# One PSUM ring of four banks and a four-step order in the first stage of a convolution and spectral-mixing block

**Profiler page.** One profiled execution on the slowest core, in us unless ns is written; L12 is line 12 of the kernel. 1 busy time (PEld: TensorE's weight loads), 2 busy tenths in 40 slices (PEclk: granted clock), 3 DMA queues, 4 the chain that ended last, 5 costly groups with the idle time before them and its releaser, 6 DMA issues. The chain is left out here.

```text
span 1592.6 us, 34784 instructions
## 1 busy us (share of the span) xinstructions
PE 1309.8 (82%) x13633; PEld 906.4 (57%) x13633; DVE 994.5 (62%) x1404; ACT 828.9 (52%) x1455; POOL 502.2 (32%) x441
## 2 busy tenths in 40 slices
PE   1888888888888888846989999999999991967757
PEld 1444444444444444412869899889899880433323
DVE  5287777767767776777647777667777760523324
ACT  0866666666666666225546556556556550222212
POOL 2135555555555555540022232222232232000000
PEclk9999999999999999968989999999999995978878
DMA  6022444444444442743499998889889876988883
GB/s 204 1 81 87 131 131 134 134 134 134 134 134 134 134 134 94 150 148 116 141 294 276 272 271 269 253 252 260 247 265 274 250 220 233 372 324 320 338 338 152
DMA packets 179612, 317.40 MB, mean 199 GB/s; under 512 B 14805, under 2 KB 154423, under 8 KB 162935
## 3 DMA queue, kind: packets, MB, share of 16 engines
q1 hardware_dynamic: 164966, 257.40, 52.0%
q0 software_dynamic: 14592, 59.26, 10.2%
HBM read 162.86 MB, written 153.76 MB: 199 GB/s over the span
## 5 line engine op out<-in xcount | busy, mean ns | idle before, releaser
L969 POOL DMA_DIRECT2D w_scratch<-wf x256 | 151.2, 594 | 454.0 <-ACT y_sb L1147 418.8
L522 PE MATMUL p_conv<-signs_padded,conv_w 128*128 128x448 bf16 x1008 | 232.4, 380 | 23.9 <-DVE x_all L701 23.9
L1028 PE MATMUL ring<-v_mov,m_sta 105*128 105x128 f16 x4096 | 234.1, 219 | 0.5 <-issue 0.5
L1028 PEld LDWEIGHTS ring<-v_mov,m_sta 105*128 105x128 f16 x4096 | 231.5, 98 | 1.0 <-issue 0.6
L551 PE MATMUL p_xt<-u_t,step_masked 98*128 98x512 f32 x256 | 148.8, 712 | 79.5 <-ACT z_sb L603 71.1
L456 POOL TENSOR_TENSOR u_t<-u_t,root 98x1024 f32<-98x1024 f32 x62 | 118.1, 1937 | 291.7 <-DVE root L745 291.7
L1164 DVE COPY hf<-ring 128x512 f32<-128x512 f32 x256 | 168.7, 689 | 27.5 <-PE ring L1028 26.5
L1147 ACT ACTIVATE hf<-ring 128x512 f32<-128x512 f32 x256 | 152.9, 597 | 59.5 <-PE ring L1028 57.6
L522 PEld LDWEIGHTS p_conv<-signs_padded,conv_w 128*128 128x128 bf16 x1008 | 101.8, 103 | 142.4 <-issue 74.5
L1297 PE MATMUL p_out<-w_in,last_masked 128*98 128x512 f32 x256 | 142.9, 643 | 23.8 <-DMA w_in<-w_scratch 23.8
L1353 ACT ACTIVATE out_sb<-p_turn 128x392 f32<-128x392 f32 x128 | 62.6, 498 | 191.7 <-PE p_turn L1309 177.4
(11 more groups left out here) (133 smaller groups left out, 1986.5 us busy)
## 6 DMA issues: line engine op xcount, KB each, us to landing
z_in<-z_scratch SPq DMA_DIRECT2D x32, 1076.5 KB, 8.3
z_scratch<-z_sb SPq DMA_DIRECT2D x16, 2048.0 KB, 8.9
y_scratch<-y_sb SPq DMA_DIRECT2D x32, 1024.0 KB, 9.0
yt<-y_scratch SPq DMA_DIRECT2D x64, 512.0 KB, 6.4
w_scratch<-wf POOLq DMA_DIRECT2D x256, 128.0 KB, 5.3
w_in<-w_scratch SPq DMA_DIRECT2D x8, 4096.0 KB, 14.9
x_all<-in_x SPq DMA_DIRECT2D x16, 1568.0 KB, 7.5
x_scratch<-x_t SPq DMA_DIRECT2D x16, 1568.0 KB
```

What stands on the lines that cost most here:

```text
L522: mm = nc.tensor.matmul(p_conv[:, g % 2, 0:CW], keep["conv_w"][:, t, :], pad[q % 2][:, rows, t % 3:t % 3 + WID], start=(t == 0), stop=(t = ...
L969: nc.gpsimd.dma_start(w_units[u, h, s, c], wf[64 * c:64 * c + 64, 2 * h + s].rearrange("p (g n) -> p g n", n=256)).then_inc(w_stored, 16)
L1028: mm = nc.tensor.matmul(bank[:, 2 * NF * i:2 * NF * i + 2 * NF], m_sta[:, 2 * e + 1 - n:2 * e + 3 - n, :].rearrange("k b d -> k (b d)"), v ...
```

**Timings so far.**

| | us |
|---|---|
| runs, median (lowest to highest of 3) | 1603.73 (1602.16 to 1607.21) |
| profiled execution, its own time | 1594.29 |
| its span in the trace | 1592.6 |
| TensorE / VectorE / ScalarE / GpSimd busy over the span | 1309.8 / 994.5 / 828.9 / 502.2 |

**Task.**

```python
x = x + _L0_conv_ref(_ln_c(x), ...)          # sign -> conv3x3 -> batchnorm, + residual
t = _to_tokens(x)
t = t + _L0_ffn_ref(_ln_t(t), ...)           # FFT filters over the tokens
x = _from_tokens(t, x)
def _ln_c(v, eps=1e-06):
    m = jnp.mean(v, axis=1, keepdims=True)
    s = jnp.var(v, axis=1, keepdims=True)
    return (v - m) / jnp.sqrt(s + eps)
```

**Change tried.** It touches only the first stage, and removes or adds no arithmetic.

- PSUM: the banks of p_cen and p_xt become one ring of four banks. Every chunk of turn_x, step1 and center gets a number (`at`) in the order in which ScalarE is done with it, and its bank is that number modulo four. One semaphore, `freed`, counts what ScalarE has read; it replaces cen_saved, sign_done, xt_squared and z_saved. A chunk waits for the one four numbers before it.
- TensorE: four steps, each with two convolutions (the last with one), two turn_x chunks and two step1 chunks; then four centers, then the eight turn_r with the three centers left behind numbers 0, 2 and 4.
- ScalarE: in each of the four steps two copies with their squares, then two z copies; the two square2 behind z in steps 2 and 3; then signs, with the square root behind the fourth; add_bias last of all.
- VectorE: residuals two by two, with the last ahead of the second sums1; both sums2 behind all residuals.
- The convolution keeps its 128 x 128 weights, and its shape is unchanged.

```diff
@@ -52,6 +52,9 @@
 CROWS = 8
 NCONV = HGT // CROWS
 CW = CROWS * WID
+NSTEP = 4
+NCEN = NCONV
+RING1 = 4
 ACH = 4
 NTOK = NA // ACH
...
-        p_cen = own.enter_context(nc.psum_tensor("p_cen", [128, 2, 512], F32))
+        ring = own.enter_context(nc.psum_tensor("ring_norm", [128, RING1, 512], F32))
         p_conv = own.enter_context(nc.psum_tensor("p_conv", [128, 2, 512], F32))
-        p_xt = own.enter_context(nc.psum_tensor("p_xt", [128, 2, 512], F32))
         p_rt = own.enter_context(nc.psum_tensor("p_rt", [128, 2, 512], F32))
 
...
+
+        at, count = {}, 0
+        for it in TURNS:
+            for j in range(4):
+                for c in (2 * j, 2 * j + 1):
+                    if there(it + 1):
+                        at["x", it + 1, c], count = count, count + 1
+                for c in (2 * j, 2 * j + 1):
+                    if there(it - 2):
+                        at["z", it - 2, c], count = count, count + 1
+            for c in range(NCEN):
+                if there(it + 2):
+                    at["cen", it + 2, c], count = count, count + 1
+
+        def bank_of(*chunk):
+            return ring[:, at[chunk] % RING1, :]
+
+        def until(*chunk):
+
+            return at[chunk] + 1
...
-                    sp.wait_ge(z_saved, NTOK * (it - 2) + NTOK)
+                    sp.wait_ge(freed, until("z", it - 2, NTOK - 1))
...
+            def bank_free(*chunk):
+
+                if at[chunk] >= RING1:
+                    pe.wait_ge(freed, at[chunk] - RING1 + 1)
+
...
-                if g >= 2:
-                    pe.wait_ge(sign_done, g - 1)
-                nc.tensor.matmul(p_cen[:, g % 2, 0:CW], keep["center"][:], x_of(q)[:, CW * c:CW * c + CW],
+                bank_free("cen", q, c)
...
                 if c == 0:
-                    pe.wait_ge(cen_saved, NCONV * q + NCONV)
-                if c < 2 and there(q - 4):
-                    pe.wait_ge(z_saved, NTOK * (q - 4) + NTOK - 1 + c)
-                elif NTOK * q + c >= 2:
-                    pe.wait_ge(xt_copied, NTOK * q + c - 1)
-                    pe.wait_ge(xt_squared, NTOK * q + c - 1)
+                    pe.wait_ge(freed, until("cen", q, NCEN - 1))
+                bank_free("x", q, c)
...
+            def convolve(q, j):
+
+                if j == 0:
+                    pe.wait_ge(freed, until("cen", q, NCEN - 1))
+                for c in range(2 * j, min(2 * j + 2, NCONV)):
+                    g = NCONV * q + c
+                    if g >= 2:
+                        pe.wait_ge(r_done, g - 1)
+                    for t in range(9):
+                        rows = slice(CROWS * c + t // 3, CROWS * c + t // 3 + CROWS)
+                        mm = nc.tensor.matmul(p_conv[:, g % 2, 0:CW], keep["conv_w"][:, t, :],
+                                              pad[q % 2][:, rows, t % 3:t % 3 + WID], start=(t == 0), stop=(t == 8))
+                    mm.then_inc(conv_ready, 1)
...
             for it in TURNS:
-                for c in range(NCONV):
+                for j in range(4):
                     if there(it):
-                        convolve(it, c)
-                    if c < 4 and there(it + 1):
-                        turn_x(it + 1, 2 * c)
-                        turn_x(it + 1, 2 * c + 1)
-                    if c >= 4 and there(it - 2):
-                        for k in range(3 * (c - 4), min(3 * (c - 4) + 3, NTOK)):
-                            step1(it - 2, k)
+                        convolve(it, j)
+                    for c in (2 * j, 2 * j + 1):
+                        if there(it + 1):
+                            turn_x(it + 1, c)
+                    for c in (2 * j, 2 * j + 1):
+                        if there(it - 2):
+                            step1(it - 2, c)
+                if there(it + 2):
+                    for c in range(4):
+                        center(it + 2, c)
                 for c in range(NTOK):
-                    if c < NCONV and there(it + 2):
-                        center(it + 2, c)
                     if there(it):
                         turn_r(it, c)
+                    if c % 2 == 0 and there(it + 2) and 4 + c // 2 < NCEN:
+                        center(it + 2, 4 + c // 2)
 
...
-                nc.scalar.activation(xc_t[q % 2][:, c, :], p_xt[0:NB, c % 2, :], ACT.Copy).then_inc(xt_copied, 1)
+                bank = bank_of("x", q, c)[0:NB]
+                nc.scalar.activation(xc_t[q % 2][:, c, :], bank, ACT.Copy).then_inc(xt_copied, 1)
                 if c % 4 == 0 and there(q - 1):
                     act.wait_ge(ssq1_done, 2 * (q - 1) + c // 4 + 1)
-                nc.scalar.activation(sq1[:, c, :], p_xt[0:NB, c % 2, :], ACT.Square).then_inc(xt_squared, 1)
+                nc.scalar.activation(sq1[:, c, :], bank, ACT.Square).then_inc(freed, 1)
 
...
             for it in TURNS:
-                if there(it + 1):
-                    for c in range(NTOK):
-                        copy_x(it + 1, c)
-                if there(it - 1):
-                    for h in range(2):
-                        square2(it - 1, h)
+                for j in range(4):
+                    for c in (2 * j, 2 * j + 1):
+                        if there(it + 1):
+                            copy_x(it + 1, c)
+                    for c in (2 * j, 2 * j + 1):
+                        if there(it - 2):
+                            save_z(it - 2, c)
+                    if j >= 2 and there(it - 1):
+                        square2(it - 1, j - 2)
+                for c in range(NCEN):
+                    if there(it + 2):
+                        signs(it + 2, c)
+                    if c == 3 and (there(it + 1) or there(it - 1)):
+                        square_root(it)
                 if there(it + 1):
                     add_bias(it + 1)
-                if there(it - 2):
-                    for c in range(NTOK):
-                        save_z(it - 2, c)
-                for c in range(NCONV):
-                    if there(it + 2):
-                        signs(it + 2, c)
-                    if c == 1 and (there(it + 1) or there(it - 1)):
-                        square_root(it)
 
...
@@ -765,31 +786,27 @@
                     mean_sum(it - 1, 0)
                 if now:
                     residual(it, 0)
+                    residual(it, 1)
                 if before:
                     mean_sum(it - 1, 1)
                     mean_scale(it - 1)
                 if now:
-                    residual(it, 1)
+                    residual(it, 2)
+                    residual(it, 3)
                 if before:
                     center_u(it - 1)
                 if now:
-                    residual(it, 2)
+                    residual(it, 4)
+                    residual(it, 5)
                 if after:
                     sums1(it + 1, 0)
                 if now:
-                    residual(it, 3)
+                    residual(it, 6)
                 if after:
                     sums1(it + 1, 1)
-                if now:
-                    residual(it, 4)
                 if before:
                     sums2(it - 1, 0)
-                if now:
-                    residual(it, 5)
-                if before:
                     sums2(it - 1, 1)
-                if now:
-                    residual(it, 6)
                 if before or after:
                     variance(it)
                 for c in range(NTOK):
```

More of the change, by code:

```diff
@@ L488, in _ @@
         def _(pe):
+            def bank_free(*chunk):
+                if at[chunk] >= RING1:
+                    pe.wait_ge(freed, at[chunk] - RING1 + 1)
             def center(q, c):
-                g = NCONV * q + c
                 if c == 0:
                     pe.wait_ge(x_loaded[q % 3], 16 * (q // 3 + 1))
-                if g >= 2:
-                    pe.wait_ge(sign_done, g - 1)
-                nc.tensor.matmul(p_cen[:, g % 2, 0:CW], keep["center"][:], x_of(q)[:, CW * c:CW * c + CW],
+                bank_free("cen", q, c)
+                nc.tensor.matmul(bank_of("cen", q, c)[:, 0:CW], keep["center"][:], x_of(q)[:, CW * c:CW * c + CW],
                                  start=True, stop=True).then_inc(cen_ready, 1)
@@ L501, in turn_x @@
                 if c == 0:
-                    pe.wait_ge(cen_saved, NCONV * q + NCONV)
-                if c < 2 and there(q - 4):
-                    pe.wait_ge(z_saved, NTOK * (q - 4) + NTOK - 1 + c)
-                elif NTOK * q + c >= 2:
-                    pe.wait_ge(xt_copied, NTOK * q + c - 1)
-                    pe.wait_ge(xt_squared, NTOK * q + c - 1)
+                    pe.wait_ge(freed, until("cen", q, NCEN - 1))
+                bank_free("x", q, c)
                 for j in range(ACH):
                     a = ACH * c + j
-                    mm = nc.tensor.transpose(p_xt[0:NB, c % 2, 128 * j:128 * j + 128], x_cen[:, a:TOK:NA],
+                    mm = nc.tensor.transpose(bank_of("x", q, c)[0:NB, 128 * j:128 * j + 128], x_cen[:, a:TOK:NA],
```

(24 more changed lines are left out.)

22 lines of the change are left out of this document (11 added, 11 removed).

**After the run.** The edit saved 2.8% of the run time.

The median of the changed kernel is 1557.2 us (4 runs, 1556.1 to 1563.6) against 1602.95 us for the kernel before (4 runs, 1600.0 to 1607.2): ratio 0.9721, with an interval of 0.9686 to 0.9755. On a second chip it took 1555.9 us against 1594.6, ratio 0.9747 (0.9719 to 0.9776). The forecast was 1554, with a range from 1532 to 1576.

The account below looks back on a forecast made before the run. TensorE's wait for ScalarE's z_sb copies was taken as the bound. Twelve middle turns from 40.49 to 37.3 us give 38.3, the ends and tail 11.1, together 49 us off 1603.7: 1554 us, range 1532 to 1576.

Parts of the forecast that it names:

- The stall and its cause: Middle turns: TensorE's 4.55 us stall for z_sb copies, behind ScalarE's squares and bias pass, goes.
- The walk: One middle turn stepped through in the new order on all engines: 35.6 us at the upper clock.
- The clock: Behind TensorE's new 2.9 us gap before turn_r 2, a 3.4 us low stretch adds 1.7 us: turn 37.3 us.
- Rival A: Middle turns: the clock stays up behind the gap; turn 35.6 us, in all 1534 us; chance 0.17.
- B: Middle turns: a long low stretch of about 6.5 us each; turn 38.8 us, in all 1572 us; chance 0.18.
- D: Low clock reaches into the next turn's front part; with four convolutions low, 45.5 us a turn, 1652 us; chance 0.04.
- E: Squares some 3 us late delay VectorE's sums; turn 40.3 us, in all 1590 us; chance 0.11 together with C.
- rival C: Bias pass delays the next turn's first copies, 2.89 us a turn; in all 1589 us; chance 0.11 together with E.
- The turns at the ends: First stage: turn 0 unchanged, turn 1 loses about 1 us, turn 14 gains 2.8, turn 15 gains 0.3.
- The tail: After turn 15: earlier square root gains 6 us, last z copies and step1 gain 3 us.
- The stages behind are untouched.: Stages after the first: no change in time, nothing in the sum for them.

Follow-up runs that it names:

- the edit that did so: VectorE's first sums2 moved ahead of the second sums1, against the changed kernel; 1515.3 us, ratio 0.9498 to the kernel before.
- the fillers in the gap: Thirteen bf16 matmuls of no use added ahead of turn_r 2, against the changed kernel; 1535.6 us, ratio 0.9622 to the kernel before.

**Why the prediction was right, and where it was not.**

**The stall and its cause.** Right. The wait for z_sb went in all 12 turns, and nothing of it came back as a wait for a ring bank in the front part.

**The walk.** Its positions held within 0.4 us: residual 6 at 20.1 (20.1), the end of the squares at 23.0 (22.6), turn_r 2 at 30.7 (30.4), the gap 2.6 (2.9), the upper-clock turn 35.9 (35.6). The missing 0.3 to 0.4 us is ScalarE: its square2 of the first half ends at 331.58 in turn 6, behind the end of turn_x 6, so the four passes start late. The walk had that operation in its sum of ScalarE's work and left it out of the order. The other half of this is that the idle time before the second sums1, which the prediction gave as 2.0 us, could be used: the edit that did so gained 40.6 us, as much as the whole change on that chip (38.7), about half of it by the order and half by the clock.

**The clock.** Right in place and size: the forecast of 1.7 us against 1.6, shown two ways (turn 3 of the same trace, and the fillers in the gap). The low stretch lasted 3.4 us, as in the row of turn 1 that the forecast took. Rival A, and the advice of the Trainium skill ("TensorE: Matmul & The Clock Gate", section "Why this matters for your kernels") from which it followed, came true in one of the twelve middle turns and failed in the others: turn 3 had the same gap of 2.60 us (its turn_r 2 at 193.02) and kept the upper level, while behind a gap of that length in the other turns the clock fell. So the length of the gap alone does not decide at 2.6 us, and what else does was not settled. Behind the gap of 0.99 us the clock stayed up in all twelve middle turns. Rivals B, D and E did not happen in the middle turns. Nor did rival C: ScalarE is idle for 2.35 us behind the bias pass.

**The turns at the ends.** Turn 1 cost 1.9 us and not 1, turn 14 gave 1.6 and not 2.8, turn 15 gave 1.7 and not 0.3: off by a microsecond each way and cancelling. The clock has a hand in turn 1: its low stretch lasted 3.4 us in the first trace of before (31.96 us), but 6.8 us in the second (33.58) and in the changed kernel (33.81). The tail gave 9.8 for 9; its two terms, 6 and 3, were not measured apart. For the 2.6 us at the start no run tells whether they are the order's: the end of turn 0 lay between 90.3 and 97.1 us in the traces of all kernels, and at 97.05 in the second one of before.

**"The stages behind are untouched."** This step failed. Their instructions are, their clock is not: 10.5 us. The prediction looked at the clock only inside the turns. Its sum had nothing for them. For the first stage it had 49 us against 51.6 measured, and 2.6 of these are the end of turn 0. With the loss of 10.5 the traces give a gain of about 41 us, which lies in the intervals of both chips (medians 45.8 and 38.7 us apart). That the median of the first chip came within 3.2 us of the forecast is in part luck: the forecast gain was 8 us too large, and the runs of that chip lie some 5 us further apart than the traces say.

**What to carry to other kernels.**

When the order of a whole turn is changed, walk the new order on every engine with the steps of the old trace, and write down each idle time that is left on the engine that ends the turn: the largest one, where data for another of its operations was there, was the next gain here. Price a pause of TensorE by what it does to the clock as well as by its length, and look at the seam to the next stage, where a changed order ahead of an unchanged pause cost 10.5 us in matmuls that nobody touched. Work of no use in a pause is a cheap test of whether the clock is what costs, and here it was also a gain.

**What was not expected of the hardware.**

The 1.2 GHz level lasted from 676.0 to 717.0 us in the changed kernel, with TensorE busy in every microsecond up to 706.5 (fp32 matmuls of 512 columns with 105 and with 35 rows in use). The Trainium skill ("TensorE: Matmul & The Clock Gate", section "Part 1: The HAM clock gate") describes activity as what releases the throttle; 30 us of these matmuls did not release it. In the kernel before the same matmuls held the 2.4 GHz level throughout, and behind 16 matmuls in bf16 with all 128 rows they did so as well. Entering at the upper level is not enough either: with the ring of two banks and with the moved bias pass they began at 2.4 GHz behind pauses of 2.22 and 2.49 us, and the clock fell some 2.4 us later (at 702.3 and 680.6). The data type alone is not the reason: step1, also in fp32 with 512 columns but with 98 rows in use, brought the clock up at 669.2 in the same trace, 5.3 us after it started. Whether rows in use or pacing makes the difference, no run tells.
